# The first rotary embedding: one projection instead of two, and its sine half exchanged between partitions by VectorE's shuffle

### What does this kernel compute?

```python
def _apply_rotary(x, cos, sin):
    d = x.shape[3] // 2
    x1, x2 = (x[..., :d], x[..., d:])
    y1 = x1 * cos + x2 * sin
    y2 = -x1 * sin + x2 * cos
    return jnp.concatenate([y1, y2], axis=3).astype(x.dtype)
...
q1, k1 = (proj(Wq1), proj(Wk1))
q2, k2 = (proj(Wq2), proj(Wk2))
v = proj(Wv)
q1, k1 = (_apply_rotary(q1, cos, sin), _apply_rotary(k1, cos, sin))
q2, k2 = (_apply_rotary(q2, cos, sin), _apply_rotary(k2, cos, sin))
s1 = jnp.einsum('bqhd,bkhd->bhqk', q1, k1)
s2 = jnp.einsum('bqhd,bkhd->bhqk', q2, k2)
causal = jnp.tril(jnp.ones((T, T), dtype=bool))
pattern = jnp.where(causal[None, None], s1 / D * (s2 / D), 0.0)
y = jnp.einsum('bhqk,bkhd->bqhd', pattern, v).reshape(B, T, C)
return y @ Wout.T
```

### What was edited?

Each projection is made once, into the first 256 columns of bank 7. The multiplication reads these columns twice, against the cosines and against the sines, and still writes 512 columns. A shuffle of VectorE then moves the sine half between partitions four apart, into a tile of its own, and the addition reads that tile. The sines' signs are turned, as they are now multiplied ahead of the exchange. A rotation counts two on its semaphore, one for the multiplication and one for the shuffle; TensorE's next projection waits for the multiplication alone. The weights that are loaded shrink from 512 KB to 256 KB. The products of zeros ahead of the first transposes go to another bank.

```diff
@@ memory
-    m.W0 = w0[:, 0:8 * P].rearrange("p (m n) -> p m n", m=8)
+    m.W0 = w0[:, 0:4 * P].rearrange("p (m n) -> p m n", m=4)
...
+    m.RX = [sbx(at, f"RX{k}", [P, 256]) for k in range(2)]
@@ sync_program
-    e.dma_start(m.VG[:, 0:P], a["w0"][:, 8 * P:9 * P]).then_inc(s.wv0, 16)
+    e.dma_start(m.VG[:, 0:P], a["w0"][:, 4 * P:5 * P]).then_inc(s.wv0, 16)
...
-            e.dma_start(m.W0, a["w0"][:, 0:8 * P].rearrange("c (m n) -> c m n", m=8)).then_inc(s.w0, 16)
+            e.dma_start(m.W0, a["w0"][:, 0:4 * P].rearrange("c (m n) -> c m n", m=4)).then_inc(s.w0, 16)
@@ query_sum
-    e.wait_ge(s.rt, 4 * b + x + 1)
+    e.wait_ge(s.rt, 2 * (4 * b + x + 1))
     if q >= 2:
         e.wait_ge(s.qm, q - 1)
-    e.tensor_tensor(m.RQ[q % 2][:], rt[:, 0:256], rt[:, 256:512], ALU.add).then_inc(s.rq, 1)
+    e.tensor_tensor(m.RQ[q % 2][:], rt[:, 0:256], m.RX[0][:], ALU.add).then_inc(s.rq, 1)
@@ rotate
-    e.tensor_tensor(rt[:], m.PS[7], m.cs[:], ALU.mult).then_inc(s.rt, 1)
+    e.tensor_tensor(rt[:].rearrange("p (k n) -> p k n", k=2), bcast(m.PS[7][:, 0:256], 1, 2),
+                    m.cs[:].rearrange("p (k n) -> p k n", k=2), ALU.mult).then_inc(s.rt, 1)
+    e.wait_ge(s.rt, 2 * i + 1)
+    e.stream_shuffle(m.RX[x % 2][:], rt[:, 256:512], [p ^ 4 for p in range(32)]).then_inc(s.rt, 1)
     if x % 2 == 1:
         if b >= 2:
             e.wait_ge((s.sc1, s.sc2)[x // 2], (12, 6)[x // 2] * (b - 1))
-        e.wait_ge(s.rt, i + 1)
-        e.tensor_tensor(m.KK[b % 2][:, x // 2, :], rt[:, 0:256], rt[:, 256:512], ALU.add).then_inc(s.ka, 1)
+        e.wait_ge(s.rt, 2 * i + 2)
+        e.tensor_tensor(m.KK[b % 2][:, x // 2, :], rt[:, 0:256], m.RX[1][:], ALU.add).then_inc(s.ka, 1)
@@ projection
     if 4 * b + x >= 1:
-        e.wait_ge(s.rt, 4 * b + x)
+        e.wait_ge(s.rt, 2 * (4 * b + x) - 1)
...
-    e.matmul(m.PS[7][:, 0:256], m.W0[:, 2 * x, :], xt, start=True, stop=True)
-    e.matmul(m.PS[7][:, 256:512], m.W0[:, 2 * x + 1, :], xt, start=True, stop=True).then_inc(s.proj, 1)
+    e.matmul(m.PS[7][:, 0:256], m.W0[:, x, :], xt, start=True, stop=True).then_inc(s.proj, 1)
@@ tensor_program
-    products_of_zeros(e, m, 9)
+    products_of_zeros(e, m, 7, 9)
...
-            products_of_zeros(e, m, 1)
+            products_of_zeros(e, m, 6, 1)
@@ _constants
-    cs[:, 256:] = si.T[d % 4] * np.where(d < 4, f(1), f(-1))[:, None]
+    cs[:, 256:] = si.T[d % 4] * np.where(d < 4, f(-1), f(1))[:, None]
```

More of the change, by code:

```diff
@@ L1938, in end_pe, with products_of_zeros @@
         i.then_inc(s.lg1, 1)
-def products_of_zeros(e, m, n):
+def products_of_zeros(e, m, bank, n):
     for _ in range(n):
-        e.matmul(m.PS[6], m.zero[:, 0:P], m.zero[:, 0:512], start=True, stop=True)
+        e.matmul(m.PS[bank], m.zero[:, 0:P], m.zero[:, 0:512], start=True, stop=True)
 def tensor_program(e, m, s):
@@ L1985, in tensor_program @@
         if v == 3 and b + 2 in ROUTED_BY:
-            e.wait_ge(s.rt, 4 * (b + 1) + 4)
+            e.wait_ge(s.rt, 2 * (4 * (b + 1) + 4) - 1)
             stage = ROUTED_BY.index(b + 2)
@@ L2168 @@
     g = {k: np.asarray(v) for k, v in inputs.items()}
-    swap = np.array([(c // 8) * 8 + (c % 8 + 4) % 8 for c in range(P)])
-    mats = []
-    for n in ("Wq1", "Wk1", "Wq2", "Wk2"):
-        w = g["L0_attn_" + n].T
-        mats += [w, w[:, swap]]
-    mats += [g["L0_attn_Wv"].T]
+    mats = [g["L0_attn_" + n].T for n in ("Wq1", "Wk1", "Wq2", "Wk2", "Wv")]
     arrays = {
```

### What does the profiler show before the change?

One profiled execution on the slowest core, in us unless ns is written; L12 is line 12 of the kernel. 1 busy time (PEld: TensorE's weight loads), 2 busy tenths in 40 slices (PEclk: granted clock), 3 DMA queues, 4 the chain that ended last, 5 costly groups with the idle time before them and its releaser, 6 DMA issues.

```text
span 1658.5 us, 47973 instructions
## 1 busy us (share of the span) xinstructions
PE 1557.1 (94%) x18329; PEld 1144.2 (69%) x18329; DVE 1029.6 (62%) x2213; ACT 1008.3 (61%) x2071; POOL 832.2 (50%) x908
## 2 busy tenths in 40 slices
PE   7999999999999999999999889899999999998885
PEld 5545444555546999999787666566667999996554
DVE  6788898877874222222599969776773222226997
ACT  5766676777765444444455467777775444446773
POOL 6334487888873555545113101477773555552432
PEclk9999999999999999999999999999999999999997
DMA  8910003100003777776344210011112232323434
GB/s 303 418 55 2 8 29 96 33 29 29 31 29 100 231 232 231 233 232 192 101 119 123 64 48 3 25 48 44 49 45 71 85 98 85 87 67 88 119 103 115
DMA packets 172416, 169.92 MB, mean 102 GB/s; under 512 B 20800, under 2 KB 139584, under 8 KB 169248
## 3 DMA queue, kind: packets, MB, share of 16 engines
q1 hardware_dynamic: 152768, 128.84, 25.9%
q0 software_dynamic: 16832, 34.64, 6.1%
q10 hardware_dynamic: 2592, 3.38, 0.7%
HBM read 97.16 MB, written 69.63 MB: 101 GB/s over the span
## 4 chain that ended last, share of the span: by engine, by line
PE 62%; POOL 11%; DVE 11%; issue 10%; ACT 4%; DMA 1%; SPq 0%; POOLq 0%; DVEq 0%; ACTq 0%
PE ps L1873 14%; PE ps L1864 14%; POOL xd L608 6%; POOL s_S L641 4%; PE ps L1669 4%; DVE s_RS L1339 4%; PE ps L1912 4%; PE ps L1900 3%; PE ps L1760 3%; PE ps L1797 3%; ACT s_PX L867 3%; PE ps L1826 2%; PE ps L1693 2%; PE ps L1855 2%; PE ps L1633 2%
## 5 line engine op out<-in xcount | busy, mean ns | idle before, releaser
L801 ACT ACTIVATE s_S<-ps 128x512 f32<-128x512 f32 x384 | 208.4, 595 | 141.4 <-PE ps L1669 141.4
L608 POOL DMA_INDIRECT xd<-s_XN,s_slots x256 | 251.7, 983 | 84.5 <-issue 63.0
L1523 DVE TENSOR_TENSOR s_PP<-ps,s_S 128x1024 f32<-128x1024 f32 x192 | 234.4, 1221 | 74.1 <-PE ps L1669 52.8
L1669 PE MATMUL ps<-s_QM,s_KK 32*128 32x512 f32 x1536 | 233.8, 639 | 2.7 <-ACT s_S L801 2.7
L890 ACT ACTIVATE s_HH<-ps,s_LG 128x256 f32<-128x256 f32 x284 | 125.5, 474 | 135.5 <-PE ps L1864 135.5
L625 POOL DMA_INDIRECT yd<-s_Y,s_to x142 | 136.4, 960 | 139.2 <-DVE s_to L1459 112.4
L641 POOL TENSOR_SCALAR_AFFINE_SELECT s_S<-s_S 128x1024 f32<-128x1024 f32 x128 | 140.8, 1100 | 113.9 <-ACT s_S L801 113.3
L890 ACT ACTIVATE s_XN<-ps,s_b1s 128x256 f32<-128x256 f32 x256 | 113.4, 474 | 126.9 <-PE ps L1864 124.6
L1339 DVE TENSOR_REDUCE s_RS<-ps 128x8 f32<-128x1024 f32 x128 | 150.4, 1216 | 63.7 <-PE ps L1764 63.7
L867 ACT ACTIVATE s_PX<-ps,s_scl 128x1024 f32<-128x1024 f32 x128 | 135.7, 1111 | 87.9 <-PE ps L1807 87.9
L625 POOL DMA_INDIRECT yd<-s_XN,s_to x128 | 122.9, 960 | 130.2 <-DVE s_to L1459 104.4
(11 more groups left out here) (227 smaller groups left out, 2924.3 us busy)
## 6 DMA issues: line engine op xcount, KB each, us to landing
s_W<-in_up_w SPq DMA_DIRECT2D x71, 256.0 KB
s_W<-in_down_w SPq DMA_DIRECT2D x71, 256.0 KB
s_X<-xd SPq DMA_DIRECT2D x135, 132.0 KB, 2.2
xd<-s_zero SPq DMA_DIRECT2D x16, 1056.0 KB, 18.1
s_YG<-yd SPq DMA_DIRECT2D x32, 256.0 KB, 3.6
s_XN<-yd SPq DMA_DIRECT2D x32, 256.0 KB, 4.2
yd<-s_zero SPq DMA_DIRECT2D x7, 1056.0 KB, 27.8
s_DBt<-in_down_b SPq DMA_DIRECT2D x71, 64.0 KB
```

The lines of the kernel that those rows point to most:

```text
L608: e.indirect_dma_start(out=xd, out_offset=bass.IndirectOffsetOnAxis(ap=m.slots[:, k, i:i + 1], axis=0), in_=m.XNp[:, i, 0:C + 1], in_offse ...
L801: e.mul(m.S1[u % 3][:, t * 512:(t + 1) * 512], m.PA[:, t * 512:(t + 1) * 512], 1.0 / 64.0).then_inc(s.ev1, 1)
L1523: e.tensor_tensor(m.PP[u % 4][:], m.PB[u % 2], m.S1[u % 3][:], ALU.mult).then_inc(s.prod, 1)
L1669: return e.matmul(out, m.KK[k][32 * r:32 * r + 32, kind, kc * P:(kc + 1) * P], m.QM[k][32 * r:32 * r + 32, kind, :, qc * P:(qc + 1) * P], ...
```

### How long did it take before?

| | |
|---|---|
| time, median of 3 runs | 1659.27 us (1654.6 to 1660.49) |
| the profiled execution | 1659.77 us, its span 1658.5 us |
| granted TensorE clock, mean | 0.985 |
| PE busy | 1557.1 us (94%) |
| DVE busy | 1029.6 us (62%) |
| ACT busy | 1008.3 us (61%) |
| POOL busy | 832.2 us (50%) |
| DMA | 169.92 MB, mean 102 GB/s |

### What did the forecast say?

TensorE sets the time until about 510 us, but the shuffles turn its gain into waits for VectorE, the limit from 68 to 300 us. Terms -5 + 3 + 3 + 3 = +4 us gave 1663 us, range 1648 to 1681.

### Faster or slower?

Change in run time: +0.56%.

| | before | after |
|---|---|---|
| median | 1659.48 us (1654.6 to 1662.98, 14 runs) | 1667.57 us (1662.35 to 1675.74, 14 runs) |
| ratio | | 1.0056, 95% interval 1.0040 to 1.0072 |
| the profiled execution's span | 1658.5 us | 1667.0 us |
| granted TensorE clock, mean | 0.985 | 0.975 |

What follows compares the result with a forecast made beforehand.

Steps and rivals of the forecast that it cites:

- the case that was given the largest chance: Whole kernel: a time within half a per cent of the kernel before, chance 0.46, against 0.21 faster and 0.33 slower.
- TensorE's 68 us: First attention stage: dropping the second matmul pair shortens each of 128 projections by 0.53 us on TensorE, 68 us in all.
- 63 rotations at 0.54 us overfill the first stretch (68 to 300 us) by 3 us, and 3 us more for order: From 68 to 300 us: 34 us of shuffle work against 31.5 us VectorE idle; 3 us over, 3 us for in-order execution.
- a shuffle takes 0.436 us: Each rotation on VectorE: shuffle 0.436 us plus 0.10 us wait on the multiplication, 0.54 us each, 69 us in all.
- from 300 us on only 5 us come back, as an in-order engine keeps most of its idle time: From 300 to 510 us: 57 rotations take 31 of VectorE's 46 us idle; of 15 us free, 5 us are gained.
- up to 3 us lost before 52 us: Before 52 us: TensorE already waits 0.95 us for a rotation, and seven shuffles there cost up to 3 us.
- The strongest way to the other side: VectorE nearly full from 300 us, TensorE working ahead: all 15 us come out, first stretch holds its pace, about 1647 us.

### Why was the prediction right in direction and range, and wrong in several of its steps?

**The forecast.** It said 1663 us, slightly slower, in a range of 1648 to 1681; measured was 1667.57 us. At 0.56% slower it lies just outside the case that was given the largest chance, within half a per cent. Its core held in part: TensorE's 68 us did not come out. From 52 to 525 us TensorE's waits for VectorE (the lines of PE below) rose from 11.5 us to 35.9 us, and its busy time over the whole kernel fell by 24 us. Before the change, then after:

```profile
PE ps L1633 <- DVE s_RT L1269: 9.4, 10, 1.8
...
PE ps L1693 <- DVE s_PP L1523: 1.8, 1, 1.8
...
PE ps L1633 <- DVE s_r0TS L1131: 0.3, 1, 0.3
```

```profile
PE ps L1637 <- DVE s_RT L1270: 21.9, 12, 2.6
PE ps L1672 <- DVE s_PP L1527: 8.2, 9, 1.6
...
PE ps L1637 <- DVE s_r0TS L1132: 2.6, 2, 1.4
PE ps L1637 <- DVE s_r0SA L1050: 1.7, 1, 1.7
PE ps L1637 <- DVE s_r0base L1110: 1.3, 1, 1.3
...
PE ps L1621 <- DVE s_RT L1270: 0.2, 1, 0.2
```

The other 44 us of the 68 stayed as busy time. The lower clock, below, accounts for 19 us of them at most; the rest was not traced further.

**The main cause of the measured outcome** is that VectorE's new work and TensorE's thinner stream meet in the blocks with the routing's work, and TensorE's clock falls there. VectorE computes the routing of the mixture of experts in between, during the first 15 of the 32 blocks. TensorE waits for VectorE (2.37 us, until 244.75), the granted clock falls to its lower level, 1.2 GHz, TensorE does the next products at half speed, VectorE idles for it (2.36 us, until 250.15) and then has a backlog again. From 68 to 300 us the mean granted clock was 0.92 instead of 1.00. A mean of 0.92 between the levels 1.00 and 0.50 is 16% of 232 us, 37 us, at the lower one, in which half is lost: an estimate of 19 us at most.

Four kernels take the two halves of the change apart. The time is that from block 0 to block 14, by the starts of the evictions of their results:

| | without the shuffle | with the shuffle |
|---|---|---|
| two products per projection | 208.18 us, the kernel before | 214.55 us, the second product unread |
| one product per projection | 202.73 us, the exchange left out | 227.52 us, the kernel after |

Beside TensorE's full stream the shuffles cost 6.4 us, beside the thinner one 24.8 us. The thinner stream gains 5.5 us without the shuffle and loses 13.0 us with it. So neither half alone costs what the two cost together. With the unread second product, and VectorE's work left as changed, the clock from 68 to 300 us was 1.00 again and the whole kernel took 1665.24 us; with that product in blocks 0 to 16 alone the clock was 0.99 and the kernel took 1655.75 us. The times in the table come from one trace of each kernel.

That the lower clock itself costs time is shown once. Two kernels with the same instructions up to block 16 ran alike up to 190 us. Then the clock was 0.69 from 190 to 195 us in one and 1.00 in the other, behind the same wait of 1.61 us, and that block took 18.11 us against 16.54 us. The executions of the kernel after go the same way: the slowest, 1675.74 us, had the lowest mean clock, 0.971, and the five with 0.979 took 1662.35 to 1667.67 us. How the 13.0 us from block 0 to block 14 divide into the clock and the waits that come ahead of it was not separated. Another share is open as well: from block 0 to block 14 VectorE's instructions, the same in both kernels, were busy for 206.19 us in the kernel after and for 198.63 us with the second product in all blocks. 5.1 us of that difference are the keys' additions, 674 ns each on average against 492 ns.

The Trainium skill, "TensorE: Matmul & The Clock Gate", section "What's actually happening", says that a gate sets the array's clock by how busy TensorE has recently been. By that rule, the trace agrees: 0.50 stands behind five microseconds in which TensorE was busy for 1.39 us, and from 68 to 510 us the clock was 1.00 in both kernels that have two products in every block.

**Step "63 rotations at 0.54 us overfill the first stretch (68 to 300 us) by 3 us, and 3 us more for order".** As the shuffles' own cost the size was nearly right: with the unread second product in all blocks, so that the shuffles remain as the change, block 0 to block 14 took 6.4 us longer, and the kernel took 1665.24 us against 1659.83 us. But that was partly luck, as VectorE was not overfull: it was busy for 214.60 of the 232 us there. The cost came in single blocks (blocks 3, 7, 8 and 10 took 1.0, 1.5, 1.0 and 1.9 us longer), and a rotation with its addition took 0.48 us longer, not 0.54 us. The start of the multiplication and that of the addition lie 0.78 us apart before (301.11 and 301.89) and 1.26 us after:

```profile
246.11 0.68 DVE L1270 TENSOR_TENSOR s_RT<-ps,s_cs 128x512 f32<-128x512 f32 x1
...
246.83 0.44 DVE L1273 STREAM_SHUFFLE s_RX<-s_RT 128x256 f32<-128x256 f32 x1
247.37 0.42 DVE L1278 TENSOR_TENSOR s_KK<-s_RT,s_RX 128x256 f32<-128x256 f32 x1
```

As the sum of the stretch the step failed, 6 us forecast and 20.2 us measured by the end of block 14, because it priced TensorE's waits at the length of VectorE's surplus and left the clock at 1.00. The term for the clock after waits was missing.

**Step "a shuffle takes 0.436 us".** Held: the 128 shuffles took 432 to 462 ns, median 444. None was drawn out, while the addition, which has the same width but two inputs in SBUF, took 424 to 1975 ns. The Trainium skill, "SBUF — State Buffer", section "Who interferes with whom", says that a VectorE instruction with two SBUF inputs contends with a GpSimd one that reads SBUF, and that one with a single such input, outside the 2-port modes, does not; the trace agrees with both halves by these numbers. The longest addition ran beside GpSimd's scatter and its mask (the second fence). The multiplication, which now reads its 256 columns twice, kept its 680 ns.

```profile
L1273 DVE STREAM_SHUFFLE s_RX<-s_RT x128: 432/444/462, 27.3 to 512.4; 128x256 f32<-128x256 f32 x128
...
L1278 DVE TENSOR_TENSOR s_KK<-s_RT,s_RX x64: 424/426/1975, 32.2 to 513.0; 128x256 f32<-128x256 f32 x64
```

```profile
271.00 0.96 POOL L609 DMA_INDIRECT xd<-s_XN,s_slots  x1 [0.31 <-issue]
...
271.39 1.98 DVE L1278 TENSOR_TENSOR s_KK<-s_RT,s_RX 128x256 f32<-128x256 f32 x1
...
271.97 1.10 POOL L642 TENSOR_SCALAR_AFFINE_SELECT s_S<-s_S 128x1024 f32<-128x1024 f32 x1
```

**Step "from 300 us on only 5 us come back, as an in-order engine keeps most of its idle time".** Too small: from block 14 to block 30 the lag behind the kernel before shrank from 20.2 to 9.2 us, so 11 us came back, more than twice the 5. These blocks take 13.33 us instead of 14.24 us. They take 13.33 us without the shuffle too, so VectorE's four shuffles per block fill waits that it had anyway. From 320 to 470 us it waited in the kernel after:

```profile
DVE s_PP L1527 <- POOL s_S L642: 5.5, 11, 1.1
DVE s_PP L1527 <- PE ps L1672: 2.4, 12, 0.4
```

Without the shuffle, from 300 to 455 us, these waits were 10.9 and 12.1 us. In both kernels the longest single wait of VectorE is the one for GpSimd's mask (1.1 and 1.6 us), and the rotation whose multiplication frees bank 7 stands behind that product. So GpSimd's mask probably sets the pace now, and TensorE's full 2.1 us per block (four times 0.53 us) do not come out. That is read from the trace and was not tried.

**Step "up to 3 us lost before 52 us".** Failed, with the sign turned: the first score product starts at 53.00 us, before the change at 54.68 us. There are also five rotations before 52 us in the kernel before, not the seven of that step. The single projection is not what brings the start forward: with the second product put back it came at 52.14 us. The clock from 20 to 30 us was 0.66 before, 0.83 after and 1.00 with the second product, single executions all. The smaller load of weights was not tried alone, so the cause stays open.

**The strongest way to the other side**, a gain of 15 us after 300 us at an unchanged first stretch, came true in its first half: the gain there was 11 us, but the first stretch did not hold its pace. With an unread second product put back up to block 16 alone, the kernel was in fact faster than before, 1655.75 us against 1659.83 us (0.9967 to 0.9988).

### What carries over to other kernels?

Work taken from a TensorE that is the fullest engine pays only as far as the next engine can follow, and where that engine has bursts of other work, the freed time collects into gaps behind which the clock can halve. So look at the granted clock by short windows, not by its mean over the span (0.985 before, 0.975 after), and try an idle product in the crowded stretch as a test: if more work makes the kernel faster and the granted clock comes back, the thinner stream and its clock are what was lost. The numbers also speak for changing only the blocks that have room on the engine that gets the work; that was not tried here for the whole change.

### What did the runs show of the hardware?

- Identical shuffles cost 6.4 us in the blocks with the routing beside TensorE's full stream, 24.8 us there beside the thinner one, and nothing in the steady blocks (13.33 us with and without them): the price of an operation is that of the stretch it falls in.
- The same wait of TensorE is not always followed by a lower clock. With the same instructions and the same wait of 1.61 us, busy for 3.39 us in the window from 190 to 195 us in both, one execution had a clock of 0.69 in it and the other 1.00. Without the shuffle, a wait of 2.22 us that ended at 459.42 stood ahead of 0.64 over four microseconds; before the change a wait of 1.76 us that ended at 479.24 was followed by 1.00. So the length of the wait and the stream around it do not settle it alone.
- An addition with two SBUF inputs, 0.42 us when alone, took up to 1.98 us in the kernel after, beside GpSimd's work, and 1.31 us at most with the second product in all blocks.
